# The first FFN step among the last weight tiles of a cross-attention and FFN kernel

**Profile.** One profiled execution on the slowest core, in us unless ns is written; L12 is line 12 of the kernel. 1 busy time (PEld: TensorE's weight loads), 2 busy tenths in 40 slices (PEclk: granted clock), 3 DMA queues, 4 the chain that ended last, 5 costly groups with the idle time before them and its releaser, 6 DMA issues.

```text
span 1350.4 us, 26081 instructions
## 1 busy us (share of the span) xinstructions
PE 1226.0 (91%) x7308; PEld 603.9 (45%) x7308; DVE 1110.1 (82%) x2209; ACT 757.6 (56%) x1587; POOL 1040.0 (77%) x969
## 2 busy tenths in 40 slices
PE   0455549999999999999999999999999999999998
PEld 0233324444444444444444444444444444444443
DVE  7999777888888888888888888888888888876554
ACT  1567774656556655655565556556556655553322
POOL 3778896888888888888888888888888878865553
PEclk9975768999999999999999999999999999999999
DMA  9845743666655665566556666666656666664222
GB/s 315 310 111 131 155 109 81 124 139 131 133 129 125 127 135 128 130 133 134 126 123 129 131 127 128 137 138 130 132 127 128 128 130 131 126 125 94 63 63 55
DMA packets 467318, 177.40 MB, mean 131 GB/s; under 512 B 431936, under 2 KB 436416, under 8 KB 466240
## 3 DMA queue, kind: packets, MB, share of 16 engines
q1 hardware_dynamic: 467264, 176.77, 58.7%
HBM read 55.05 MB, written 16.78 MB: 53 GB/s over the span
## 4 chain that ended last, share of the span: by engine, by line
PE 72%; DVE 10%; POOL 7%; issue 5%; ACT 3%; DMA 2%; DVEq 0%; POOLq 0%; ACTq 0%; SPq 0%
PE bk_acc L688 7%; PE bk_gate L688 7%; PE bk_gate L690 7%; PE bk_acc L690 7%; PE bk_acc L689 7%; PE bk_gate L689 7%; PE bk_up L688 7%; PE bk_up L689 7%; PE bk_up L690 7%; DVE area L1241 2%; DMA area<-area 2%; PE bk_row L688 2%; PE bk_row L689 2%; PE bk_row L690 2%; PE bk_s L655 2%
## 5 line engine op out<-in xcount | busy, mean ns | idle before, releaser
L757 ACT ACTIVATE bk_ht<-area 128x512 f32<-128x512 f32 x127 | 76.4, 602 | 287.8 <-POOL area L934 287.8
L916 POOL TENSOR_TENSOR area<-area 128x512 f16<-128x512 f32 x127 | 147.2, 1159 | 99.4 <-ACT area L793 99.4
L911 POOL TENSOR_TENSOR area<-area 128x512 f32<-128x512 f32 x127 | 134.7, 1060 | 107.1 <-DVE area L1083 106.9
L688 PE MATMUL bk_acc<-down_t,area 128*128 128x512 f16 x512 | 194.1, 379 | 2.5 <-DMA area<-area 2.4
L688 PE MATMUL bk_gate<-gate_t,area 128*128 128x512 f16 x512 | 194.8, 381 | 0.8 <-DVE area L1101 0.7
L689 PE MATMUL bk_gate<-gate_t,area 128*128 128x512 f16 x512 | 194.8, 380 | 0.0
L690 PE MATMUL bk_gate<-gate_t,area 128*128 128x512 f16 x512 | 194.6, 380 | 0.0
L689 PE MATMUL bk_acc<-down_t,area 128*128 128x512 f16 x512 | 194.0, 379 | 0.0
L690 PE MATMUL bk_acc<-down_t,area 128*128 128x512 f16 x512 | 194.0, 379 | 0.0
L688 PE MATMUL bk_up<-up_t,area 128*128 128x512 f16 x512 | 193.6, 378 | 0.0
L689 PE MATMUL bk_up<-up_t,area 128*128 128x512 f16 x512 | 193.6, 378 | 0.0
(11 more groups left out here) (208 smaller groups left out, 2772.7 us busy)
## 6 DMA issues: line engine op xcount, KB each, us to landing
area<-in_x_dram SPq DMA_DIRECT2D x64, 256.0 KB, 3.0
area<-area SPq DMA_TRANSPOSE x577, 3.1
x_scratch<-area SPq DMA_DIRECT2D x32, 256.0 KB, 2.2
area<-x_scratch SPq DMA_DIRECT2D x32, 256.0 KB, 2.9
out_dram<-area SPq DMA_DIRECT2D x32, 256.0 KB, 2.2
gate_t<-in_L_ffn_gate_w_dram SPq DMA_DIRECT2D x4, 1024.0 KB, 9.6
up_t<-in_L_ffn_up_w_dram SPq DMA_DIRECT2D x1, 4096.0 KB, 19.2
down_t<-in_L_ffn_down_w_dram SPq DMA_DIRECT2D x1, 4096.0 KB, 21.1
```

The lines of the kernel that those rows point to most:

```text
L688: pe.matmul(dst, lhs_hi, rhs_hi, start=start, stop=False)
L911: nc.gpsimd.tensor_tensor(blocks(hd), blocks(yq[(c - 1) % 2]), spread(hm[(c - 1) % 2], NB), ALU.mult).then_inc(hd_ready, 1)
L916: nc.gpsimd.tensor_tensor(hdp[:, 1, :], hd, hdp[:, 0, :], ALU.subtract).then_inc(hlo_ready, 1)
```

**Starting point.**

| | us |
|---|---|
| median of 3 runs | 1350.54 (1350.1 to 1351.79) |
| the profiled execution | 1352.22 |
| its span | 1350.4 |
| TensorE busy (matmuls) | 1226.0, 91% of the span |
| VectorE busy | 1110.1, 82% |
| GpSimd busy | 1040.0, 77% |
| ScalarE busy | 757.6, 56% |

**Computes.**

```python
x = x + xattn(layernorm(x), ctx, ctx)        # 32 batches, 128 tokens, 512 channels; ctx 128 channels
x = x + ffn(layernorm(x))                    # inner width 2048

# xattn: RMS norm and rope on q (16 heads of 32) and k (4 kv heads), causal softmax, @ w_out.T
# ffn:
def mx_dequant(t):                           # in blocks of 32 along the last axis
    blocks = t.reshape(rows, feat // 32, 32)
    scales = maximum(max(abs(blocks), -1) / 448, 1e-30)
    q = (blocks / scales[..., None]).astype(float8_e4m3fn).astype(float32)
    return (q * scales[..., None]).reshape(rows, feat)
gate = mx_dequant(x) @ mx_dequant(gate_w).T
up   = mx_dequant(x) @ mx_dequant(up_w).T
out  = mx_dequant(silu(gate) * up) @ mx_dequant(down_w).T
```

**Patch.** Every engine's step 0 is taken out of `drive` and laid among the last tiles. TensorE does gate of step 0 behind the transposition of the fourth last tile and up behind that of the third last; the rest of step 0 follows the last tile. ScalarE and VectorE have the softmax part and tanh of step 0 before their last tiles. For that the last four tiles are transposed into `bk_acc` and `bk_pt`, which leaves `bk_gate` and `bk_up` to the step, and |y| of the second last tile is written to `yq[1]` in SBUF. `hm` and `hinv` get room of their own. The block maxima of the FFN's input in the leading steps, and what GpSimd makes of them, are called with the number of the next tile.

```diff
--- before.py
+++ after.py
@@ -105,7 +105,7 @@
         FQ, FK, FS, FV, FW, FO, FTH, FFL, FWO, FTMP = (fac[:, n:n + 1] for n in range(10))
 
 
-        AREA = 24736
+        AREA = 24744
         area = sb("area", [P, AREA], F32)
         taken = [0]
 
@@ -157,6 +157,8 @@
         mv2 = carve(4)
         arg2 = carve(2)
         rstd2 = carve(2)
+        hm = [carve(NB) for _ in range(2)]
+        hinv = [carve(NB) for _ in range(2)]
 
 
         shared = taken[0]
@@ -168,8 +170,7 @@
         hpart = [carve16(1024).rearrange("p (n t) -> p n t", t=P) for _ in range(2)]
         x1f = [carve(C) for _ in range(2)]
         yout = [carve(C) for _ in range(2)]
-        hm = [carve(NB) for _ in range(2)]
-        hinv = [carve(NB) for _ in range(2)]
+
 
 
         taken[0] = shared
@@ -355,7 +356,7 @@
         def drive(eng, step):
 
             lo, hi = GROUP, STEPS - 4 * GROUP
-            for s in range(0, lo):
+            for s in range(1, lo):
                 step(s - s % GROUP, s % GROUP)
             with eng.Fori(lo // GROUP, hi // GROUP) as group:
                 b = eng.snap(group * GROUP)
@@ -405,7 +406,13 @@
 
         def t_bank(t):
 
-            return bk_acc if t == SLOTS - 1 else t_banks[t % 3]
+            if t >= SLOTS - 4:
+                return (bk_acc, bk_pt)[t % 2]
+            return t_banks[t % 3]
+
+        def a_bank(m):
+
+            return yq[1] if m == 3 * TILES - 2 else a_banks[m % 2][:]
 
         def slot(m):
 
@@ -590,6 +597,7 @@
                 if i == WO_AT + KT + 3:
                     sp.wait_ge(w_t, WO_AT + KT)
                 early_steps(i, step)
+            step(0, 0)
             sp.wait_ge(setup_done, 1)
 
             drive(sp, step)
@@ -600,17 +608,7 @@
 
         @block.tensor
         def _(pe):
-            def step(b, c):
-                live = not isinstance(b, int)
-                kc = c + LEAD
-
...
-
+            def gate(b, c):
                 if ffn_live(b, c):
                     j, rows = c % J, xq[(c // 4) % 2]
                     if j == 0:
@@ -621,6 +619,11 @@
                         last = three(bk_gate[:], rows[:, k, :], rows[:, KT + k, :], gate_t[:, 0, k, cols],
                                      gate_t[:, 1, k, cols], k == 0, k == KT - 1)
                     last.then_inc(g_ready, 1)
+
+            def up(b, c):
+                if ffn_live(b, c):
+                    j, rows = c % J, xq[(c // 4) % 2]
+                    cols = slice(j * 512, (j + 1) * 512)
                     ge(pe, hst, 2 * b + 2 * c)
                     if final(b, c):
                         for half in range(2):
@@ -634,6 +637,17 @@
                             last = three(bk_up[:], rows[:, k, :], rows[:, KT + k, :], up_t[:, 0, k, cols],
                                          up_t[:, 1, k, cols], k == 0, k == KT - 1)
                         last.then_inc(u_ready, 1)
+
+            def others(b, c):
+                live = not isinstance(b, int)
+                kc = c + LEAD
+
+                def unit(lag):
...
@@ -682,6 +696,11 @@
                         last = three(bk_acc[:], tile[:, hi, :], tile[:, lo, :], down_t[:, 0, KT * j + n, :],
                                      down_t[:, 1, KT * j + n, :], j == 0 and n == 0, j == J - 1 and n == KT - 1)
                     last.then_inc(d_done, 1)
+
+            def step(b, c):
+                gate(b, c)
+                up(b, c)
+                others(b, c)
 
             def three(dst, lhs_hi, lhs_lo, rhs_hi, rhs_lo, start, stop):
 
@@ -715,7 +734,9 @@
                     else:
                         pe.wait_ge(w_d, rounded(t) + 1)
                         src = wd[rounded(t) % 2]
-                    if 3 <= t < SLOTS - 1:
+                    if t >= SLOTS - 3:
+                        wait_lo(pe, t - 2)
+                    elif 3 <= t < SLOTS - 4:
                         wait_lo(pe, t - 3)
                     for n in range(4):
                         last = pe.matmul(t_bank(t)[:, n * P:(n + 1) * P], src[:, n * P:(n + 1) * P], ident[:],
@@ -724,16 +745,20 @@
                 if i == SCALE_AT[3] + 1:
                     pe.wait_ge(w_scale, 3)
                 early_steps(i, step)
-
-            for t in range(SLOTS - 4, SLOTS - 2):
-                wait_lo(pe, t)
-
+                if i == SLOTS - 2:
+                    wait_lo(pe, SLOTS - 7)
+                    gate(0, 0)
+                if i == SLOTS - 1:
+                    wait_lo(pe, SLOTS - 6)
+                    up(0, 0)
+
+            others(0, 0)
             drive(pe, step)
 
 
         @block.scalar
         def _(act):
-            def step(b, c):
+            def first(b, c):
                 live = not isinstance(b, int)
                 kc = c + LEAD
 
@@ -779,6 +804,16 @@
                         ge(act, pt_in[(kc - 3) % 2], turned(b, kc - 3))
                     nc.scalar.activation(pp[:, 0, :], sm[kc % 2].rearrange("p h t -> p (h t)"), ACT.Copy
                                          ).then_inc(ph_ready, 1)
+
+            def later(b, c):
+                live = not isinstance(b, int)
+                kc = c + LEAD
...
@@ -846,6 +881,10 @@
                     nc.scalar.activation(parts[par][:, NH:NQK, 0::2, :],
                                          qc[:, NH:NQK, :].unsqueeze(2).broadcast_to([P, NK, 2, HD]), ACT.Copy
                                          ).then_inc(qhi_ready, 4)
+
+            def step(b, c):
+                first(b, c)
+                later(b, c)
 
             act.wait_ge(tab_ready, 1)
             act.wait_ge(tab_fac, 1)
@@ -868,7 +907,7 @@
                     act.wait_ge(w_y, m + 1)
                     if m >= 2:
                         act.wait_ge(w_q, m - 1)
-                    nc.scalar.activation(a_banks[m % 2][:], wy[m % 4], ACT.Abs, scale=SNAP).then_inc(w_a, 1)
+                    nc.scalar.activation(a_bank(m), wy[m % 4], ACT.Abs, scale=SNAP).then_inc(w_a, 1)
                 t = i - 3
                 if 0 <= t < SLOTS:
                     act.wait_ge(w_t, t + 1)
@@ -876,12 +915,28 @@
                     dst, scale = weight_slot(t)
                     nc.scalar.activation(dst(0), src, ACT.Identity, scale=scale).then_inc(w_hi, 1)
                 early_steps(i, step)
-
+                if i == SLOTS - 1:
+                    first(0, 0)
+
+            later(0, 0)
             drive(act, step)
 
 
         @block.gpsimd
         def _(pool):
+            def scaled(b, c):
+                live = not isinstance(b, int)
+                kc = c + LEAD
+
+                def tile_live(p):
+                    return (kc - p) % 4 == 0 and (live or 0 <= b + kc - p < STEPS)
+
+                if tile_live(11):
+                    ge(pool, xsc_ready, b + kc - 11 + 4)
+                    ge(pool, xd_ready, b + kc - 11)
+                    nc.gpsimd.tensor_tensor(blocks(xy), blocks(xn2), spread(xsc[:, NB:2 * NB], NB), ALU.mult
+                                            ).then_inc(xy_ready, 4)
+
             def step(b, c):
                 live = not isinstance(b, int)
                 kc = c + LEAD
@@ -969,11 +1024,8 @@
                     nc.gpsimd.tensor_tensor(blocks(xn2), blocks(xy), spread(xsc[:, 0:NB], NB), ALU.mult
                                             ).then_inc(xd_ready, 4)
 
-                if tile_live(11):
-                    ge(pool, xsc_ready, b + kc - 11 + 4)
-                    ge(pool, xd_ready, b + kc - 11)
-                    nc.gpsimd.tensor_tensor(blocks(xy), blocks(xn2), spread(xsc[:, NB:2 * NB], NB), ALU.mult
-                                            ).then_inc(xy_ready, 4)
+                if live or b + c >= 0:
+                    scaled(b, c)
 
                 if tile_live(10):
                     ge(pool, arg2_ready, b + kc - 10 + 4)
@@ -1019,7 +1071,10 @@
                     nc.gpsimd.tensor_tensor(blocks(wd[m % 2]), blocks(wy[m % 4]),
                                             spread(wblk[w][:, 0, n * NB:(n + 1) * NB], NB), ALU.mult
                                             ).then_inc(w_d, 1)
+                early_steps(i - 2, scaled)
                 early_steps(i - 1, step)
+
+            step(0, 0)
             drive(pool, step)
 
 
@@ -1043,6 +1098,26 @@
                 if unit(2):
                     ge(v, sm_ready, b + kc - 1)
                     v.tensor_reduce(nmax[kc % 2], sm[kc % 2], AX, ALU.max, negate=True).then_inc(nmax_ready, 1)
+
+            def block_peaks(b, c):
+                live = not isinstance(b, int)
+                kc = c + LEAD
+
+                def tile_live(p):
+                    return (kc - p) % 4 == 0 and (live or 0 <= b + kc - p < STEPS)
+
+                if tile_live(11):
+                    ge(v, xn2_ready, b + kc - 11 + 4)
+                    ge(v, xd_ready, b + kc - 11)
+                    ge(v, x1_ready, b + kc - 11 + 4)
+                    v.tensor_reduce(xmax_ps, blocks(xn2), AX, ALU.max, apply_absolute_value=True).then_inc(xst, 2)
+
+                if tile_live(11):
```

(19 more changed lines are left out.)

**Forecast.** The end follows when TensorE gets through step 0, as it is nearly always busy afterwards. Gate in idle time, then up and transpositions, start step 1 3.7 us earlier; likely gain 3.3 us gives 1347.2 us, range 1345.7 to 1349.6.

**Effect.** The kernel needs nearly the same time, 0.26% less.

The changed kernel took 1347.44 us, the median of 8 runs (1345.34 to 1350.38). The kernel before took 1351.49 us in the 8 runs beside them (1350.1 to 1352.43). The ratio is 0.9974 with a 95% interval of 0.9964 to 0.9985: faster by 3.5 us (2.0 to 4.9 us, the interval times 1351); the two medians lie 4.05 us apart. The profiled execution of the changed kernel took 1350.38 us, the slowest of its eight, and 1.8 us less than that of before (1352.22). The span is 1348.6 us.

A forecast was written before the change was run, and what follows sets the result against it.

The forecast's parts named there:

- Step 1 earlier by 3.7 us, taken as 3.3 with the risk of the clock: TensorE: step 1 starts at about 210.3 instead of 214.08 us, 3.7 us earlier; likely gain 3.3 us.
- The low part of VectorE: VectorE's write that the transposition after step 0's gate needs: end put at 205.3 us instead of 204.0.
- The 1.4 us for scores and maximum: VectorE, ahead of that low part: step 0's scores 0.75 us and a maximum of about as much.
- the sum: TensorE's times added from gate of step 0 at 199.2 us to step 1 at about 210.3 us.
- From the third last tile's transposition to step 1: TensorE: a transposition 0.6 us, up with the small attention products 3.1, two more transpositions 1.2.
- the case against it: TensorE's wait of some 1.7 us after gate drops the clock to 0.50: 2 us more, gain 1.7 us.
- Little should be given back: After step 0: VectorE, ScalarE and GpSimd get its scores, tanh and scales 3 to 5 us earlier too.
- The feared way to slower: Last low parts behind step 0's waits and SyncE's later release hold up steps 1 and 2: 1353.5 us; slower 0.04.
- The block maxima under the next tile's number: VectorE: the input's maxima stay between the same two instructions, so they were given no gain.
- |y| in SBUF: Given no gain beyond freeing bk_acc.

The follow-up runs named there:

- the second trace: Profiled execution of the changed kernel with the block maxima of the leading steps and GpSimd's product put back under their old tile number; 1347.64 us, ratio 0.9977.

**Why the prediction held, and which steps of it did not.**

The changed kernel took 1347.44 us against 1351.49 us, ratio 0.9974 (0.9964 to 0.9985). 1347.2 us was predicted, with 1345.7 to 1349.6 as the range and a gain of 3.3 us from step 0's FFN products in idle time of TensorE. That forecast counted from 1350.54 us, the median of three earlier runs of the kernel before, 0.95 us under the one measured beside the changed kernel. The mechanism was right and its sizes were off in opposite directions, so that the number came out this close is in part luck.

**The main cause** is that step 0 is done in TensorE's idle time between the last weight tiles by all the engines together. In the profiled executions step 4's gate starts 39.96 us after the fourth last tile's transposition instead of 42.23 (39.26 in a trace with the same order on TensorE, VectorE and ScalarE), so 2.3 to 3.0 us of the 3.5 are won there; beyond that point TensorE is busy nearly all the time in both, and the traces do not place the rest. The start of step 4 follows VectorE: its product with step 0's up comes 13.44 us after that transposition instead of 15.73 (12.73 in the second trace), which is the same 2.3 and 3.0 us. Neither half does it alone: with step 0's gate and up among the tiles on TensorE, but its scores, softmax and tanh behind them, the kernel took 1350.97 us, ratio 1.0005; with scores and exp ahead but TensorE's order kept, 1350.95 us, ratio 1.0000. In the first of these TensorE stood 2.03 and 2.85 us for VectorE behind the last tile. The banks of the last four tiles were not tried apart.

**Step 1 earlier by 3.7 us, taken as 3.3 with the risk of the clock: missed in its size.** It was 1.66 us earlier in absolute time (212.42 against 214.08), and 1.4 or 2.1 us earlier counted from the same tile in two traces. The steps that failed:

- The low part of VectorE (its reading of a tile's low half, which frees the PSUM bank for the third last tile) was put at 205.3 us as its end and came at 206.1. The 1.4 us for scores and maximum ahead of it were right. The other 0.8 us belong to this one execution: ScalarE waited 1.18 us for a transfer, against 0.18 before, and VectorE 2.44 us for ScalarE ahead of the block maxima, against 1.44. In two other traces with this order these were 0.22 and 1.48 us, and 0.21 and 1.47 us. Gate of step 0 also waited 0.64 us for a transfer, which the sum did not have; gate was done 2.15 us before the next transposition could start, so this moved nothing.
- From the third last tile's transposition to step 1 the prediction had 4.9 us, with the clock up across the idle time. It took 6.14 us in both traces. After 2.15 us without work the granted clock was 0.58 from 206 to 210 us, the lower level of 1.2 GHz for most of it, and 0.62 after 1.92 us in the second trace. With that idle time filled by unused matmuls it stayed at 1.00 and the same stretch took 4.45 us, so the fall of the clock costs 1.69 us there. The prediction had this as the case against it, priced at 2 us, with a gain of 1.7 us; 1.8 us is what the profiled executions differ by. The Trainium skill, in "TensorE: Matmul & The Clock Gate", section "HAM oscillation — how this bites in real kernels", tells of the same thing: an array that waits between its matmuls goes back to half rate and has to come up again. The trace agrees: 0.58 behind the idle stretch of 2.15 us, and matmuls of 0.63 us until about 209.8 us.

**"Little should be given back": right, and more was won.** Step 1 to step 4 took 25.39 us instead of 26.25, a term that the sum put at nothing. Before, VectorE got step 0's up just ahead of step 1's gate and reached the scores of step 3 some 22.3 us later, and TensorE waited 0.69 us for it there. In the changed kernel up is done two transpositions (0.88 us) ahead of step 1's gate, so VectorE is further ahead of TensorE and the wait is gone. Moving step 0's scores is not what removed it: in the kernel before with scores and exp ahead, with and without filled idle time, TensorE still waited 0.69 us there. In the changed kernel with its idle time filled up came early enough that VectorE was not ready for it, and the wait was back at 0.65 us. So the clock's fall cost less by step 4 than by step 1.

**The feared way to slower did not come.** The prediction feared that the tiles' last low parts, now behind step 0's waits, would hold up steps 1 and 2. They came at 213.47 and 214.01 us on VectorE, instead of 205.89 and 207.56, but from step 1 to step 4 TensorE waited only once, 0.35 us at step 4's gate, as before (0.36).

**The block maxima under the next tile's number: right.** They stand between the same two instructions on VectorE. With this part undone the kernel took 1347.64 us, ratio 0.9977, which can't be told from 0.9974. |y| in SBUF was not tried by itself; it frees the bank into which the fourth last tile goes.

**Is it only a warmer TensorE?** No. With unused matmuls in the idle time of the kernel before, step 0's gate ran at the full clock and step 1 started 2.0 us sooner after the same tile, but the kernel took 1349.5 us, ratio 0.9996 (0.9987 to 1.0005), so the interval leaves room for 1.8 us at most: TensorE then waited 1.6 us at step 4's gate for the transposed input that the other engines make.

**What stays open.** How much of the median the clock's fall costs: with it prevented the ratio was 0.9971, inside the interval of the changed kernel, though the profiled execution was 1.8 us shorter up to step 4. The profiled execution of the changed kernel was its slowest. Of its eight runs the three with a mean granted clock of 0.966 took 1345.3 to 1345.9 us and the five at 0.962 or 0.963 took 1347.2 to 1350.4, while with the idle time filled all eight runs had 0.964 or more and lay within 2 us. This fits a fall of the clock in step 0 in some runs and not in others, but a mean over the whole run does not say where the clock was low. And with both the filling and the scores ahead in the kernel before, the 1.6 us wait at step 4 went away and the time still did not fall (1351.69 us, ratio 1.0004). The scores then delayed step 0's gate by 0.84 us, and the stretch behind step 4 was 1.4 us longer than before in its one trace; whether that is chance or comes with this order is open.

**What to carry to other kernels.**

Where a busy engine takes over from a stage that it waits in, work of the next stage laid into its idle time counts only if the engines that feed and drain it move along: each half alone brought nothing here, both together 3.5 us. Look at what the moved work pushes back on the engines ahead of the next handover: with 1.4 us of scores put ahead on VectorE TensorE's idle stretch was 1.92 to 2.15 us, with them put back 0.61 us, and only behind the longer ones the clock fell. Look also for the engine that sets the next handover; here step 4 came sooner by as much as VectorE's product did, not by as much as TensorE's step 1. And judge a change of this size by marks in the trace that lie on either side of it, since the stretches before and behind differ by up to 2 us from run to run.

**What the runs showed of the hardware.**

A stretch of 2.15 us without matmuls was followed by a granted clock of 0.58 from 206 to 210 us, though gate had ended at the full level; 1.92 us gave 0.62. The clock fell just behind the idle stretch, not in it: after 1.92 us the transposition still took 0.63 us, near its 0.60 at the full level, and two matmuls 0.38 and 0.39 us, and then they took 0.60 and 0.63 us. With 0.61 us of idle time in the same place the clock stayed at 1.00. In the same traces an idle time of 1.26 us at about 185 us left the matmul behind it at 0.39 us, the length that it has at the full level. With the idle time filled with matmuls that nothing uses it was 1.00 from 202 to 214 us.

The eight traces fall into two groups ahead of the last four tiles, and both groups hold kernels with and without the change: the same transposition started between 196.44 and 196.89 us in four of them and between 197.85 and 198.41 in the other four. The largest part arises behind the transposition at about 143.4 us: the next one followed 5.1 to 5.6 us later in the four early traces and 6.2 to 6.5 us later in the four late ones. The granted clock from 140 to 160 us was 0.76 in the early ones and 0.67 in the late ones.
